# Routed feed-forward in sorted blocks: token numbers travel with the rows, and each block's sum is written straight to the output

## What was changed

- A table `sorted_id` in DRAM gets, besides each scattered row, the row's token number, by 64 further indirect scatters of GpSimd. Places that no token takes hold 2 x 8192.
- The sums X (attention added) are stored to `x2_rows` in DRAM by SyncE in the value part, each quarter when it is done.
- The gate and up weights and two thirds of the down weights are loaded in the value part, once the first half of the scores is used up; the last third of the down weights is loaded in the expert stage.
- In the expert stage GpSimd fetches for each block the 128 rows of `x2_rows` that belong to it (indirect, with a bounds check), VectorE adds them to the down product in place of its copy, and GpSimd scatters the sum into the output by token number. `sorted_y`, the gathers back, the adds per batch and the stores per batch are gone.
- The loop over blocks is written out in full; the expert's number is loaded into a register once per block, behind the gate and up matmuls of the block before.

```diff
...
-        sorted_y = nc.dram_tensor("sorted_y", [NBLK * P, D], F32, kind="Internal").ap()
+        sorted_id = nc.dram_tensor("sorted_id", [NBLK * P, 1], F32, kind="Internal").ap()
+        x2_rows = nc.dram_tensor("x2_rows", [B * S, D], F32, kind="Internal").ap()
...
+                sp.dma_start(sorted_id.rearrange("(p n) a -> p (n a)", p=P), nobody).then_inc(zero_out, 16)
...
+                nc.gpsimd.memset(nobody, float(2 * B * S)).then_inc(zeroed, 1)
...
+        GUWf = OT_all[:, :, :].rearrange("p b s -> p (b s)")[:, 0:NE * 2 * FI]
+        DWf = OT_all[:, :, :].rearrange("p b s -> p (b s)")[:, NE * 2 * FI:NE * 2 * (FI + D)]
+        IDT = OT_all[:, :, :].rearrange("p b s -> p (b s)")[0:NBLK, NE * 2 * (FI + D):NE * 2 * (FI + D) + P]
...
+                def store_x2(q):
+                    sp.wait_ge(x2_done, q + 1)
+                    for b in range(q // 2 * HB + q % 2, q // 2 * HB + HB, 2):
+                        sp.dma_start(x2_rows[b * S:(b + 1) * S, :].rearrange("(n p) d -> p n d", p=P), X[:, b]).then_inc(x2_stored, 16)
+                store_x2(0)
+                sp.wait_ge(spread_done, 2 * NPV)
+                sp.wait_ge(id_scattered, 16 * NTILE)
+                sp.dma_start(IDT, sorted_id.rearrange("(n p) a -> n (p a)", p=P)).then_inc(ids_in, 16)
+                sp.dma_start(GUWf, a["gate_up"]).then_inc(ew_in, 16)
+                for c in range(2):
+                    sp.dma_start(DWf.rearrange("p (e c d) -> p e c d", e=NE, c=2)[:, :, c, :],
+                                 a["down"][c * P:(c + 1) * P, :].rearrange("p (e d) -> p e d", e=NE)).then_inc(ew_in, 16)
+                for q in range(1, 4):
+                    store_x2(q)
+                sp.wait_ge(x2_stored, 16 * B)
...
+                for j in range(NTILE):
+                    pool.indirect_dma_start(sorted_id, bass.IndirectOffsetOnAxis(pos[:, j:j + 1], 0),
+                                            idf[:, j:j + 1], None).then_inc(id_scattered, 16)
...
+                link(nc.vector.tensor_reduce(mxl[:, 0:1], before, AX.X, ALU.add))
+                nc.vector.tensor_scalar(idf, iota64, mxl[:, 0:1], float(P - 1), ALU.subtract, ALU.add)
...
-        GUW = carve([P, NE, 2 * FI])
-        DW = carve([P, NE, len(FC), D])
-        GUWf, DWf = GUW.rearrange("p e f -> p (e f)"), DW.rearrange("p e c d -> p (e c d)")
         XB, XBT = carve([P, 4, P]), carve([P, 2, P])
         TH, HH = carve([P, 2, FI]), carve([P, 2, FI])
-        HT, YB = carve([P, 2, 3 * P]), carve([P, 4, D])
+        HT, YB, X2 = carve([P, 2, 3 * P]), carve([P, 4, D]), carve([P, 4, D])
+        ids, DW2f = carve([P, NBLK]), carve([P, NE * D])
...
-                sp.dma_start(GUW, a["gate_up"].rearrange("p (e f) -> p e f", e=NE)).then_inc(ew_in, 16)
-                for c, w in enumerate(FC):
-                    sp.dma_start(DW[0:w, :, c, :], a["down"][c * P:c * P + w, :].rearrange("p (e d) -> p e d", e=NE))\
-                      .then_inc(ew_in, 16)
...
-                def load(n, s):
-                    sp.wait_ge(xb_ps, n + 1)
-                    sp.dma_start(XB[:, s, :], sorted_x[bass.ds(n * P, P), :]).then_inc(xb_in[s], 16)
-
-                def store(n, s):
-                    sp.wait_ge(y2_sb, n + 3)
-                    sp.dma_start(sorted_y[bass.ds(n * P, P), :], YB[:, s, :]).then_inc(y2_out[s], 16)
-
-                for n in range(8):
-                    load(n, n % 4)
-                with sp.Fori(1, NBLK // 4 - 1) as i:
-                    for s in range(4):
-                        load(i * 4 + (s + 4), s)
-                        store(i * 4 + (s - 4), s)
-                for n in range(NBLK - 8, NBLK):
-                    store(n, n % 4)
-                for b in range(B):
-                    sp.wait_ge(a_add, b + 1)
-                    sp.dma_start(out[b].rearrange("(n p) d -> p n d", p=P), X[:, b]).then_inc(out_done, 16)
-                sp.wait_ge(out_done, 16 * B)
+                for n in range(NBLK):
+                    if n == 1:
+                        sp.dma_start(DW2f[0:FC[2], :], a["down"][2 * P:2 * P + FC[2], :]).then_inc(ew_in, 16)
+                    if n >= 4:
+                        sp.wait_ge(xb_ps, n - 3)
+                    sp.dma_start(XB[:, n % 4, :], sorted_x[n * P:(n + 1) * P, :]).then_inc(xb_in[n % 4], 16)
...
-                    if has(3):
-                        s = (u - 3) % 4
-                        dve.wait_ge(y2_ps, n)
-                        dve.wait_ge(y2_out[s], (i + (u - 3) // 4) * 16 + 16)
-                        nc.vector.tensor_copy(YB[:, s, :], psY[:, s % 2, 0:D]).then_inc(y2_sb, 1)
...
-                for b in range(B):
-                    dve.wait_ge(gathered[b // 2], 16 * NST * 2)
-                    nc.vector.tensor_tensor(X[:, b], X[:, b], HX[:, b], ALU.add).then_inc(a_add, 1)
+                    if n >= 3:
+                        m = n - 3
+                        dve.wait_ge(y2_ps, m + 1)
+                        dve.wait_ge(x2_in[m % 4], 16 * (m // 4 + 1))
+                        if m >= 4:
+                            dve.wait_ge(out_done[m % 4], 16 * (m // 4))
+                        nc.vector.tensor_tensor(YB[:, m % 4, :], psY[:, m % 2, 0:D], X2[:, m % 4, :], ALU.add).then_inc(y2_sb, 1)
...
-                pe.wait_ge(ew_in, 64)
-
-                def expert(n):
-                    return pe.value_load(eb[0:1, bass.ds(n, 1)], min_val=0, max_val=NE - 1)
-
-                pe.sem_inc(gu_ps, 2)
-                pe.sem_inc(ht_ps, 2)
-                pe.sem_inc(y2_ps, 2)
-
-                def body(i, u, has):
-                    n = i * 4 + u
-                    if has(0):
-                        pe.wait_ge(xb_in[u], i * 16 + 16)
-                        pe.wait_ge(xb_sb, n + 1)
-                        nc.tensor.transpose(psXB[:, 0:P], XB[:, u, :], ident[:, :]).then_inc(xb_ps, 1)
-                    if has(1):
-                        s = (u - 1) % 2
-                        pe.wait_ge(xb_sb, n + 1)
-                        wait_apart(pe, hh_sb, n)
-                        e = expert(n - 1)
+                pe.wait_ge(ew_in, 48)
+                pe.wait_ge(ids_in, 16)
+                nc.tensor.transpose(psY[:, 1, 0:NBLK], IDT, ident[0:NBLK, 0:NBLK]).then_inc(ids_ps, 1)
+                of = {}
+                for n in range(NBLK + 3):
+                    if n < NBLK:
+                        pe.wait_ge(xb_in[n % 4], 16 * (n // 4 + 1))
+                        if n:
+                            pe.wait_ge(xb_sb, n)
+                        nc.tensor.transpose(psXB[:, 0:P], XB[:, n % 4, :], ident[:, :]).then_inc(xb_ps, 1)
+                        if n == 0:
+                            of[0] = pe.value_load(eb[0:1, 0:1], min_val=0, max_val=NE - 1)
+                    if 1 <= n <= NBLK:
+                        s = (n - 1) % 2
+                        pe.wait_ge(xb_sb, n)
+                        if n >= 3:
+                            pe.wait_ge(hh_sb, n - 2)
                         for c in range(2):
                             ins = nc.tensor.matmul(psGU[:, s, c, 0:FI], XBT[:, s, :],
-                                                   GUWf[:, bass.ds(e * (2 * FI) + c * FI, FI)], start=True, stop=True)
+                                                   GUWf[:, bass.ds(of[n - 1] * (2 * FI) + c * FI, FI)], start=True, stop=True)
                         ins.then_inc(gu_ps, 1)
-                    if has(2):
-                        pe.wait_ge(hh_sb, n + 1)
-                        pe.wait_ge(ht_sb, n - 1)
+                        if n < NBLK:
+                            of[n] = pe.value_load(eb[0:1, n:n + 1], min_val=0, max_val=NE - 1)
...
-                        wait_apart(pe, y2_sb, n - 2)
-                        e = expert(n - 3)
...
+                        if m == 0:
+                            pe.wait_ge(ew_in, 64)
+                        if m == 1:
+                            pe.wait_ge(ids_ready, 1)
+                        e = of.pop(m)
...
+                rows = out.rearrange("b s d -> (b s) d")
+
+                def fetch(n):
+                    if n >= 4:
+                        pool.wait_ge(y2_sb, n - 3)
+                    pool.indirect_dma_start(X2[:, n % 4, :], None, x2_rows,
+                                            bass.IndirectOffsetOnAxis(ids.bitcast(I32)[:, n:n + 1], 0),
+                                            bounds_check=B * S - 1, oob_is_err=False).then_inc(x2_in[n % 4], 16)
+                pool.wait_ge(ids_ready, 1)
+                for n in range(3):
+                    fetch(n)
+                for n in range(NBLK):
+                    if n + 3 < NBLK:
+                        fetch(n + 3)
+                    pool.wait_ge(y2_sb, n + 1)
+                    pool.indirect_dma_start(rows, bass.IndirectOffsetOnAxis(ids.bitcast(I32)[:, n:n + 1], 0),
+                                            YB[:, n % 4, :], None, bounds_check=B * S - 1, oob_is_err=False)\
+                        .then_inc(out_done[n % 4], 16)
```

(132 more changed lines are left out.)

## What the kernel has to compute

```python
xn = _layernorm(x)
x = x + _L1_attn_ref(xn, ...) + _L1_ffn_ref(xn, ...)

def _L1_ffn_ref(hidden_states, router_w, gate_w, up_w, down_w):   # I = 352, E = 8
    routing_indices = argmax(einsum('sbh,eh->sbe', hidden_states, router_w), -1)
    for e in range(E):
        mask = (routing_indices == e)[..., None]
        xe = where(mask, hidden_states, 0.0)
        g = einsum('sbh,ih->sbi', xe, gate_w[e])
        u = einsum('sbh,ih->sbi', xe, up_w[e])
        ye = einsum('sbi,hi->sbh', silu(g) * u, down_w[e])
        out = out + where(mask, ye, 0.0)
    return out
```

## The kernel as it stood

| | |
|---|---|
| measured, three runs | 1661.2 us median (1660.86 to 1665.41) |
| the profiled execution's own time | 1661.97 us |
| its span in the trace | 1660.2 us |
| busy: PE / DVE / ACT / POOL | 1254.7 / 1199.6 / 641.7 / 678.6 us |
| mean granted TensorE clock | 0.883 |

### Its profile

The page is one execution under the profiler, slowest core; times in us unless marked ns, Lnnn a source line. Parts: engine busy times, 40 slices in busy tenths (PEclk is TensorE's granted clock), DMA queues, the critical chain, the costliest instruction groups (busy, mean ns, idle before and its releaser), DMA issues. The chain is left out here.

```text
span 1660.2 us, 27939 instructions
## 1 busy us (share of the span) xinstructions
PE 1254.7 (76%) x9697; PEld 578.3 (35%) x9698; DVE 1199.6 (72%) x1918; ACT 641.7 (39%) x1378; POOL 678.6 (41%) x875
## 2 busy tenths in 40 slices
PE   5959789899988999858846744689699948888700
PEld 3525333333333333335511100123233326666500
DVE  5737589999999999757759999889877714444311
ACT  4626357777777777724421021001000013444300
POOL 4636434444444444433217700168466510000076
PEclk9979879999999999978867567789799979999955
DMA  3444322121122112000001100000000031111133
GB/s 86 112 126 112 111 102 56 45 61 57 46 57 56 46 59 58 5 7 1 1 11 51 48 1 0 0 0 0 0 1 0 0 117 45 47 44 47 34 98 103
DMA packets 78910, 76.92 MB, mean 46 GB/s; under 512 B 15692, under 2 KB 70348, under 8 KB 78668
## 3 DMA queue, kind: packets, MB, share of 16 engines
q1 hardware_dynamic: 74699, 67.01, 14.1%
q0 software_dynamic: 4096, 8.40, 1.7%
HBM read 44.43 MB, written 30.41 MB: 45 GB/s over the span
## 5 line engine op out<-in xcount | busy, mean ns | idle before, releaser
L618 ACT ACTIVATE BIG<-psST 128x512 f32<-128x512 f32 (+1 forms) x768 | 361.8, 523 | 158.4 <-PE psST L579 145.8
L637 DVE TENSOR_REDUCE NM<-psS 128x2 f32<-128x1024 f32 (+3 forms) x512 | 385.9, 804 | 25.8 <-PE psS L565 25.8
L529 POOL TENSOR_SCALAR_AFFINE_SELECT BIG<-BIG 128x256 f32<-128x256 f32 x512 | 201.9, 406 | 277.3 <-ACT BIG L618 277.0
L882 POOL TENSOR_TENSOR BIG<-BIG 128x2048 f32<-128x2048 f32 x32 | 172.4, 5387 | 206.5 <-DVE BIG L1040 206.5
L1040 DVE SCALAR_TENSOR_TENSOR BIG<-BIG,relv,psA 128x1024 f32<-128x1024 f32 (+1 forms) x144 | 160.3, 1159 | 49.3 <-PE psA L1101 47.9
L592 PE MATMUL psO<-BIG 128*32 128x512 f32 (+3 forms) x2048 | 178.5, 443 | 0.3 <-POOL BIG L529 0.2
L556 PE MATMUL psS<-BIG 48*128 48x512 bf16 (+3 forms) x1024 | 151.2, 310 | 34.4 <-DVE NM L637 21.2
L1310 POOL DMA_INDIRECT HX<-sorted_y,pos x64 | 60.5, 946 | 261.0 <-DMA sorted_y<-BIG 241.8
L579 PE MATMUL psST<-BIG 50*128 50x512 bf16 (+3 forms) x1024 | 136.1, 303 | 32.7 <-ACT BIG L618 8.4
L1111 PE MATMUL psY<-BIG,WC 128*128 128x512 f32 x256 | 134.1, 651 | 4.6 <-ACT BIG L917 3.2
L1220 DVE SCALAR_TENSOR_TENSOR BIG<-BIG,psGU 128x352 f32<-128x352 f32 x72 | 37.5, 521 | 133.2 <-ACT BIG L1251 133.2
(11 more groups left out here) (159 smaller groups left out, 2059.1 us busy)
## 6 DMA issues: line engine op xcount, KB each, us to landing
q_stack<-BIG SPq DMA_DIRECT2D x32, 192.0 KB, 2.7
k_stack<-BIG SPq DMA_DIRECT2D x32, 192.0 KB, 3.0
BIG<-q_stack SPq DMA_DIRECT2D x64, 96.0 KB
BIG<-k_stack SPq DMA_DIRECT2D x64, 96.0 KB
sorted_x<-BIG SPq DMA_DIRECT2D x8, 576.0 KB, 5.5
BIG<-sorted_x SPq DMA_DIRECT2D x72, 64.0 KB, 1.8
sorted_y<-BIG SPq DMA_DIRECT2D x72, 64.0 KB, 1.6
X<-in_x SPq DMA_DIRECT2D x16, 256.0 KB, 3.5
```

What stands on the lines that cost most here:

```text
L529: ins = nc.gpsimd.affine_select(block_of, block_of, [[0, 2], [1, P]], ALU.is_ge, 0.0, base=0, channel_multiplier=-1)
L618: nc.scalar.activation(PR[:, v % PRING, ab, 0:w], psST[:, (2 * v + ab) % 3, 0:w], ACT.Exp)\
L637: ins = nc.vector.tensor_reduce(NM[:, u // GU % 2, :, hp, qb], psS[:, 2 * (u % 2):2 * (u % 2) + 2, c0:c0 + (qb + 1) * P], AX.X, ALU.max, n ...
L882: nc.gpsimd.tensor_tensor(PV[:, k % 3, 0], PV[:, k % 3, 0], PV[:, k % 3, 1], ALU.add).then_inc(pv_added, 1)
```

## Measured

Run time went down by 5.2%.

| | before | after |
|---|---|---|
| measured, median | 1661.1 us (1660.86 to 1665.41, 4 runs) | 1575.7 us (1572.41 to 1578.18, 4 runs) |
| ratio | | 0.9479, 95% interval 0.9452 to 0.9506 |
| span of the profiled execution | 1660.2 us | 1576.3 us |
| GpSimd busy | 678.6 us | 882.9 us |

Faster by 85.4 us. The forecast was 1560 us: the time lies in its range, 15.7 us above its centre. The 40 slices of the changed kernel (39.4 us each), in the order PE, DVE, POOL: GpSimd is now busy in nearly every slice from the scores to the end, and TensorE works into the last slice.

What follows compares the result with a forecast made beforehand. The prediction took the loop of 72 blocks to be bound by TensorE, with waits for transfers before and behind it. 1661.2 - 84 - 7 - 10 = 1560 us, range 1540 to 1588.

Steps and rivals of the forecast that it cites:

- The tail: After the last block: 64 gathers, adds and stores, 89 us, give way to one scatter; 84 us taken off.
- The head: Between the previous stage's last add and the first block: weights load earlier, about 8 us remain; 7 us taken off.
- The scatters of token numbers: 64 added scatters, 80 us on GpSimd before its first product sum, where it is idle; cost 0 to 2 us.
- The loop: 72 blocks of the routed feed-forward: unrolled, with one register load a block instead of two, gives back about 10 us.
- two indirect transfers a block on GpSimd: In the block loop: 1.25 us each, 2.5 us a block, just under TensorE's pace, so not binding.
- the way to a slower end: In the block loop: bounds-checked indirect transfers cost 2.1 us or more each, 4.2 us a block, 1665 us; slower 0.02.

## Looking back

### Why the prediction was right in its sum, and where two of its terms failed

**The main cause.** The change makes the kernel 85.4 us faster (1661.1 to 1575.7 us) because the end of the kernel no longer gathers the experts' results back into token order. Before, VectorE finished the last block at 1571.1 us, and GpSimd then issued 64 gathers, one every 1.25 us, while TensorE stood still and VectorE and SyncE only added and stored what had been gathered. With only these gathers taken out of the kernel before, the time fell by 64.4 us (1663.6 to 1599.25 us, one run each on one chip) and the tail from 89.1 to 19.0 us. The changed kernel also takes the adds and stores that stood behind them into the loop, and its tail is 8.5 us. The traces put 80.6 us of the gain there.

**The tail, forecast at -84 us: right but for 3.4 us, measured -80.6 us.** The forecast had counted one scatter, 1 us of issue and 2.5 to 3.5 us of landing. When the last block is added, three scatters are still to be issued at 1.29 us each, 2.6 us more, and 4.8 us pass from the end of the last issue to the end of the kernel. GpSimd's queue is not all of it: with the fetches of x issued by SyncE two scatters were left, the last issue ended 2.1 us behind the last add, and the tail still took 9.9 us. What fills the last microseconds was not looked into.

**The head, forecast at -7 us: right, measured -8.7 us.** With the weights loaded earlier, 7.3 us in place of 16.0 us pass between the last add of the attention and the first transpose. These 7.3 us are the store of the last quarter of the sums, the end of the block and one load of 64 KB.

**The scatters of token numbers, forecast at 0 to 2 us because GpSimd was idle there: wrong.** Without them the kernel took 1561.9 us, so they cost 13.8 us. The step that failed is their size: 64 at 1.25 us, 80 us in all, which would have been over before GpSimd's first product sum. They took 131 us. The 1.25 us came from gathers issued while VectorE stood nearly idle. (The scatters of the rows themselves ran beside VectorE instructions with two SBUF inputs that nearly all last 1.31 us or less. They took 1.07 us each on average before the change, most of them 0.96 + 0.30 us, about the length of one such instruction, which hid the coupling.) In the scores VectorE runs instructions with both inputs in SBUF, of 2.28 us each, and GpSimd got out one scatter per such instruction (1.96 + 0.30 us); once VectorE's inputs came partly from PSUM, the same scatters took 0.95 us again. GpSimd so reached its first product sum at 1099.2 us, TensorE waited for it once for 18.1 us, and VectorE in turn 21.2 us for TensorE. Scatters of 512-byte rows put in place of the 4-byte ones took just as long (median 1.95 against 1.92 us), and the kernel with them 1572.8 us, so the small rows are not the cause. That VectorE's instructions are the cause is read from the timeline, and no run changed them. The Trainium skill, "SBUF — State Buffer", section "Who interferes with whom", says that a VectorE instruction with two SBUF inputs contends with a GpSimd instruction that reads SBUF, and that one with at most one SBUF input, outside the 2-port modes, does not. The trace agrees on both: 1.96 us beside the first kind, 0.95 us beside the second.

**The loop, forecast at -10 us: the direction right, the mechanism half right, measured -17.7 us.** The forecast gave TensorE 10 us for a loop written out with one early load of the expert's number, and said that two indirect transfers a block on GpSimd would not bind. Two terms were mis-sized and partly cancel.

- TensorE gains more than was counted. From the fifth to the 24th block the changed kernel runs at 2.29 us a block (in its chain of waits the gate and up matmuls start at 1389.27, 1391.56 and 1393.86), not at the 2.7 us that the sum implied (2.85 us less 10 us over 72 blocks). With the loop written out and nothing else changed, a block took 2.68 us and the kernel 8.7 us less. The other 0.39 us a block are idle issue ahead of the weight loads of the gate and up matmuls, 28.6 us in that kernel and 1.4 us in the changed one. It went when the expert's number was loaded once and early and a step on a semaphore ahead of these matmuls fell away; which of the two did it was not isolated.
- GpSimd does bind, which the forecast denied. It compared 2.5 us of issue on GpSimd with TensorE's old pace of 2.85 us, and not with the pace that TensorE would have once the change had freed it. Each of the two indirect transfers takes 1.02 + 0.30 us here, 2.64 us a block, not the 2.1 us or more each that the forecast named as the way to a slower end, but enough to bind. GpSimd issues without a pause, TensorE keeps ahead of it up to the 24th block, and the 47 blocks behind that take 2.64 us each. With the fetches of x moved to SyncE the loop took 172.5 us in place of 194.5 us and the kernel 1555.0 us: 20.7 us are lost to GpSimd's second issue. That run fetched rows that lie one behind the other, and so takes GpSimd's issue and the scattered reading away together; that GpSimd's issue is what binds is seen in the pace, 2.64 us.

**Where the 15.7 us above the forecast come from.** That the sum came so near is in part luck, as errors of both signs met in it: had GpSimd kept up, the kernel would have taken 1555.0 us, and without the scatters of token numbers 1561.9 us. By the traces the head and the loop were 9.4 us better than forecast and the tail 3.4 us worse. The scatters cost 13.8 us against 0 to 2 us. The rest of the stretch before the experts, up to 9.3 us of the 23.1 us by which it is longer in the one trace than in the other, is not pinned on any part of the change: 5.7 us of it are there before the first scatter, in a stretch that varied from 865.3 to 873.4 us between executions of kernels that hardly differ in it. Of the remaining 3.6 us about 2 lie within what executions of kernels alike in that stretch differ by. (The traces differ by 83.9 us and the medians by 85.4 us, which is why these parts add up to 17 us and not to 15.7.)

### What to carry to other kernels

Results that would be put back in order at the end can be scattered block by block to their final place if each row carries its address: the scatter then runs beside the matmuls, and only the last few blocks' transfers are left behind the loop. Before work is moved to an "idle" engine, compare its time with the pace that the other engines will have after the change, and take its duration from a stretch in which the other engines do what they will do there. GpSimd's indirect transfers in particular should be timed beside the VectorE instructions that will run with them.

### What the runs showed of the hardware that was not expected

- An indirect transfer took GpSimd 0.95 us to issue when VectorE was nearly idle or read one input from PSUM, and 1.96 us beside 2.28 us instructions of VectorE with two inputs in SBUF. Some took 4.16 to 4.29 us, two such instructions. Beside instructions of the same kind that last 1.31 us, the scatters of the rows took 0.96 us, again about one per instruction.
- The width of the scattered rows, 4 or 512 bytes, left the issue time as it was, but the narrow rows landed later: 6.2 against 3.2 us.
- In the loop an issue took 1.02 us with two indirect transfers a block and 0.97 us with one. What makes the difference was not tried.
